# Pairwise products of embedding columns: every store cut into two halves of the samples, one from each of two DMA queues

**Profiler page.** One profiled execution on the slowest core, in us unless ns is written; L12 is line 12 of the kernel. 1 busy time (PEld: TensorE's weight loads), 2 busy tenths in 40 slices (PEclk: granted clock), 3 DMA queues, 4 the chain that ended last, 5 costly groups with the idle time before them and its releaser, 6 DMA issues.

```text
span 197.8 us, 231 instructions; the slowest of 8 cores (196.7 to 197.8 us)
## 1 busy us (share of the span) xinstructions
DVE 145.0 (73%) x127; POOL 0.2 (0%) x4
## 2 busy tenths in 40 slices
DVE  2999999999999999999999999999793000000000
POOL 0000000000000000000000000000000000000000
DMA  5999999999999999999999999999999999999897
GB/s 111 352 379 354 360 357 357 351 358 355 353 351 369 351 335 344 354 356 350 364 350 354 347 354 354 348 358 351 355 363 345 362 349 352 333 361 354 311 363 263
DMA packets 10674, 68.18 MB, mean 345 GB/s; under 512 B 1072, under 2 KB 3120, under 8 KB 5680
## 3 DMA queue, kind: packets, MB, share of 16 engines
q1 hardware_dynamic: 8912, 66.46, 95.3%
q10 hardware_dynamic: 1760, 1.70, 2.6%
HBM read 2.10 MB, written 66.06 MB: 345 GB/s over the span
## 4 chain that ended last, share of the span: by engine, by line
DMA 42%; DVE 33%; issue 0%; SPq 0%; DVEq 0%
DMA unit_dram<-products 40%; DVE products L166 33%; DMA x<-x_dram 2%; SPq L206 0%; SPq L205 0%; DVEq L176 0%
## 5 line engine op out<-in xcount | busy, mean ns | idle before, releaser
L166 DVE TENSOR_TENSOR products<-x 128x256 f32<-128x256 f32 (+4 forms) x127 | 145.0, 1225 | 5.1 <-DMA x<-x_dram 3.9
L246 POOL MEMSET const-bfloat16-1.0<- 128x1 bf16 x1 | 0.1, 101 | 0.0
L246 POOL MEMSET const-uint8-127<- 128x1 uint8 x1 | 0.1, 101 | 0.0
L246 POOL MEMSET const-float32-0.0<- 128x1 f32 x1 | 0.1, 98 | 0.2 <-issue 0.2
L246 POOL MEMSET const-float32-1.0<- 128x1 f32 x1 | 0.1, 98 | 0.0
## 6 DMA issues: line engine op xcount, KB each, us to landing
unit_dram<-products SPq DMA_DIRECT2D x10, 1312.0 KB, 7.7
unit_dram<-products SPq DMA_DIRECT2D x9, 1344.0 KB, 8.0
unit_dram<-products SPq DMA_DIRECT2D x8, 1376.0 KB, 7.9
unit_dram<-products SPq DMA_DIRECT2D x14, 512.0 KB, 9.4
unit_dram<-products SPq DMA_DIRECT2D x6, 1024.0 KB, 14.5
unit_dram<-products SPq DMA_DIRECT2D x2, 2048.0 KB, 19.3
unit_dram<-products SPq DMA_DIRECT2D x4, 992.0 KB, 5.4
unit_dram<-products SPq DMA_DIRECT2D x1, 3200.0 KB, 21.7
```

What stands on the lines that cost most here:

```text
L166: return nc.vector.tensor_tensor(out, in0, in1, MULT)
L246: nc = bacc.Bacc("TRN2", target_bir_lowering=False, num_devices=CORES)
```

**Starting point.**

| what | value |
|---|---|
| time, median of 3 runs | 199.4 us (198.6 to 199.55) |
| profiled execution | 199.09 us, span of its slowest core 197.8 us |
| spans of the eight cores | 196.7 to 197.8 us |
| VectorE busy | 145.0 us, 73% of the span, 127 instructions |
| DMA | 68.18 MB, mean 345 GB/s |
| chain that ended last | 42% DMA, 33% VectorE |

**Task.**

```python
F, D = (32, 64)
x = inputs.reshape(-1, F, D)                       # 2048 samples
xt = jnp.transpose(x, (0, 2, 1))
had = jnp.einsum('bhd,bmd->bhmd', xt, xt)
had = had.reshape(B, F, D, D)
iu, ju = jnp.triu_indices(D, k=1)
V = had[:, :, iu, ju]                              # 2016 products of each field
return V.reshape(B, -1)
```

**Change tried.** ScalarE gets a store loop of its own. For each store, SyncE issues samples 0 to 63 and ScalarE samples 64 to 127. Both add 16 to the same semaphore, so every wait for a store asks for 32 where it asked for 16. ScalarE's four later loads are now issued between its first stores.

```diff
+STORE_HALVES = 2
...
-        return 16 * len(range(slot, paced, IN_FLIGHT))
+        return 16 * STORE_HALVES * len(range(slot, paced, IN_FLIGHT))
...
         def act_program(act):
             for n in ACT_FIRST_LOADS:
                 load(act, n)
-            for pieces, n in ACT_LATER_LOADS:
-
-                act.wait_ge(piece_computed, pieces)
-                load(act, n)
+            computed = paced = 0
+            later_loads = dict(ACT_LATER_LOADS)
+            for u in range(PACED_FROM):
+                for c0, c1, _ in early_pieces(u):
+                    computed += 1
+                    act.wait_ge(piece_computed, computed)
+                    act.dma_start(out_drams[u][P // STORE_HALVES:, c0:c1],
+                                  products[u % BUFFERS][P // STORE_HALVES:, c0:c1]
+                                  ).then_inc(piece_stored[u % BUFFERS], 16)
+                    if computed in later_loads:
+                        load(act, later_loads[computed])
+            for u in range(PACED_FROM, len(UNITS)):
+                computed += 1
+                act.wait_ge(piece_computed, computed)
+                for c0, c1 in shares_of(u):
+                    slot = paced % IN_FLIGHT
+                    if paced >= IN_FLIGHT:
+
+                        act.wait_ge(slot_stored[slot], slot_count(slot, paced))
+                    act.dma_start(out_drams[u][P // STORE_HALVES:, c0:c1],
+                                  products[u % BUFFERS][P // STORE_HALVES:, c0:c1]
+                                  ).then_inc(slot_stored[slot], 16)
+                    paced += 1
...
-                    dve.wait_ge(piece_stored[u % BUFFERS], 16 * early_stores(u % BUFFERS, u))
+                    dve.wait_ge(piece_stored[u % BUFFERS], 16 * STORE_HALVES * early_stores(u % BUFFERS, u))
...
-                    sp.dma_start(out_drams[u][:, c0:c1],
-                                 products[u % BUFFERS][:, c0:c1]).then_inc(slot_stored[slot], 16)
+                    sp.dma_start(out_drams[u][:P // STORE_HALVES, c0:c1],
+                                 products[u % BUFFERS][:P // STORE_HALVES, c0:c1]
+                                 ).then_inc(slot_stored[slot], 16)
```

More of the change, by code:

```diff
@@ L195, in sp_program @@
                     sp.wait_ge(piece_computed, computed)
-                    sp.dma_start(out_drams[u][:, c0:c1],
-                                 products[u % BUFFERS][:, c0:c1]).then_inc(piece_stored[u % BUFFERS], 16)
+                    sp.dma_start(out_drams[u][:P // STORE_HALVES, c0:c1],
+                                 products[u % BUFFERS][:P // STORE_HALVES, c0:c1]
+                                 ).then_inc(piece_stored[u % BUFFERS], 16)
             for u in range(PACED_FROM, len(UNITS)):
@@ L205, in sp_program @@
                         sp.wait_ge(slot_stored[slot], slot_count(slot, paced))
-                    sp.dma_start(out_drams[u][:, c0:c1],
-                                 products[u % BUFFERS][:, c0:c1]).then_inc(slot_stored[slot], 16)
+                    sp.dma_start(out_drams[u][:P // STORE_HALVES, c0:c1],
+                                 products[u % BUFFERS][:P // STORE_HALVES, c0:c1]
+                                 ).then_inc(slot_stored[slot], 16)
                     paced += 1
             for b in range(BUFFERS):
-                sp.wait_ge(piece_stored[b], 16 * early_stores(b, PACED_FROM))
+                sp.wait_ge(piece_stored[b], 16 * STORE_HALVES * early_stores(b, PACED_FROM))
             for slot in range(IN_FLIGHT):
```

**Effect.** Change in run time: +13.5%.

The kernel became slower: 226.08 us (225.42 to 227.08) against 199.22 us before, a ratio of 1.135 (95% interval 1.133 to 1.138). The span of the profiled core rose from 197.8 to 224.1 us.

The account below looks back on a forecast made before the run. The prediction took DMA transfers, with engines at a share of about one, to bound the kernel; unchanged bytes and rates, a doubtful gain and mostly hidden completions summed to no real change: 198.9 us, range 195.5 to 202.0.

Parts of the forecast that it names:

- 66.06 MB written and 2.10 MB read at the same rates give the same 198 us span.: Whole span: the change moves no byte away and the same 16 engines stay the limit, so 198 us remains.
- as much being in flight as before: Store slots: each still waits for both halves of its store, so the amount in flight was to stay unchanged.
- Two queues at 367 GB/s, a possible gain of 7 us: Stores: if 367 against 352 GB/s at 10 to 20 us came from two queues, about 7 us would go; little weight.
- Completions as the way to slower, 202.2 us: Each engine: 59 more completion packets at 47 ns, none hidden, add 2.8 us; most expected hidden; slower overall had chance 0.28.
- The later loads behind stores, with slack: ACT queue: four later loads wait behind stores, but VectorE needs their tile 1 data only after nine units of tile 0.
- The tail, a few tenths of a us back: End of the kernel: engines run dry behind the last shares, and the change may give back a few tenths of a us.

**Why the prediction was wrong.**

**The main cause.** Stores that read only partitions 0 to 63 of SBUF, or only 64 to 127, got some 207 GB/s with all 16 engines busy; stores that reach over all 128 got 352. With both queues reading partitions 0 to 63 (samples 0 to 63 were written twice), and everything else as in the change, the kernel ran at 207 to 209 GB/s from 35 to 100 us and took 330.49 us. In the changed kernel itself, each half had the engines to itself for a moment: samples 64 to 127 at 207 to 209 GB/s between 80 and 82 us, samples 0 to 63 at 209 GB/s between 87.2 and 89 us. With the halves taken as even and odd samples, so that each store reaches over all partitions, the same two queues with as many stores of the same size took 201.05 us, against 226.08 us for the change and 199.22 us before it. With each store cut by columns, over all partitions, it was 202.43 us. With only the rows in DRAM alternating and the partitions in halves, it was 225.25 us. So 25.0 of the 26.9 us lost go back to which partitions a store reads in SBUF.

The Trainium skill's page "SBUF — State Buffer", section "Door 1: The DMA port swizzle", says that partitions 0 to 63 reach 8 of SBUF's 16 DMA ports, and gives about 218 GB/s for them. The 207 GB/s measured here are 5% under that figure and agree with it. The Trainium skill's page "SBUF — State Buffer", section "Can I just issue two DMAs to hit both halves?", has two such transfers only 6% faster together than one; here both halves in flight moved 341 to 345 GB/s between 20 and 60 us, far above 207, and the measurement decides.

**How 207 GB/s became 13.5%.** For 352 GB/s together, two halves that move evenly need 176 each, less than 207. Between 20 and 60 us, where both queues are full of unpaced stores, SyncE's moved 199 GB/s and ScalarE's 145: together 344, with neither above 207. Later the engines are divided less evenly. ScalarE's stores of 688 KB took 8.7 us to land and SyncE's 6.5, and a new share is issued only when both halves of the one two before have landed. The trace has the queue, the bytes, the start and the duration of every packet, so one can count how many engines work for each queue at a time. On the slowest core, in steps of 0.1 us, the steps from 60 us on with at least 13 busy engines divide as follows (a queue counts as alone when the other has less than half an engine):

| engines divided between the two queues | the change: share of the time from 60 us on, GB/s | even and odd samples: the same |
|---|---|---|
| up to 3:2 | 20%, 343 | 8%, 354 |
| 3:2 to 3:1 | 30%, 320 | 14%, 355 |
| more than 3:1, neither alone | 34%, 289 | 45%, 357 |
| one queue alone | 10%, 239 | 27%, 363 |

With even and odd samples the engines are divided even less evenly, and the rate doesn't fall. With the lower and upper 64 the rate falls as the division grows uneven. Against 352 GB/s, the second and third row of the change hold 14.4 us of loss, the lone halves 5.0 us, and stretches with fewer than 13 busy engines 5.1 us. The common waits have a part in it, but the runs don't show how large a part: with each queue pacing its own stores the median core took 210.4 us instead of 221.1 in the profiled run, though over four runs the slowest core took from 217 to 246 us.

**"66.06 MB written and 2.10 MB read at the same rates give the same 198 us span."** This is the step that failed. The bytes did stay the same (68.19 MB). The rates didn't: 304 GB/s in the mean against 345. I had read a DMA share of one as engines at their peak, and so the rate as a property of the engines. But the engines' share was 0.99 at 313 GB/s after the change and 1.00 at 208 GB/s with all reads from partitions 0 to 63. A slow packet counts as busy for as long as it takes: a packet of 11,008 bytes took 493 ns in the median before the change and 849 ns with all reads from partitions 0 to 63. The prediction also counted on as much being in flight as before; that did not help, since the two halves of it were not moved evenly.

**Two queues at 367 GB/s, a possible gain of 7 us.** Not there. With even and odd samples in two queues the rate from 100 to 140 us was 352 GB/s, that of one queue. So the higher rate before didn't come from the number of queues. It stood in the early stretch with loads in it; whether the loads made it, no run shows.

**Completions as the way to slower, 202.2 us.** I had priced 59 more completion packets per engine at 47 ns each, 2.8 us. That was the wrong mechanism for the change, and the price was too high: 1664 of the 1760 packets that the 47 ns come from carry 1 KB of data each, while the 4-byte completion packets took 9 ns in the median, which makes some 0.5 us. Against the 199.12 us of the kernel before beside them, twice the stores in two queues did cost 1.9 us with even and odd samples (201.05 us) and 3.3 us with halves by columns (202.43 us); that the 2.8 us lie near these is luck. The trace points elsewhere: with even and odd samples, between 75 and 80 us, SyncE's queue waited for ScalarE's half and the rate was 229 GB/s at a share of 0.59, which is 5 x (352 - 229)/352 = 1.7 us, nearly the 1.9 lost. That is a reading of the trace; no run took it apart from the completions.

**The later loads behind stores, with slack.** The four later loads of ScalarE's queue stood behind its stores, and the delay was to meet slack. This held: VectorE waited 3.7 us for loads after the change and 3.9 us before, all of it at the start.

**The tail, a few tenths of a us back.** Not there: in the last 4 us the rate was 197 GB/s at a share of 0.75, and 242 at 0.64 before. The last 38 us before the change were no plain fall either: between the 340 and the 228 GB/s stood 381 between 190 and 194 us.

**What to carry to other kernels.**

When a transfer is split, keep every part over all 128 partitions: cut by columns, or deal the partitions out in turn, but don't give one queue the lower and the other the upper 64. A DMA share of one says that the engines are occupied, not that they are at their rate; before splitting a DMA-bound stream, look at how long its packets take and what they read. No split of the stores was faster here than the kernel before; the two over all partitions cost 1.9 and 3.3 us. If two streams have separate limits, what keeps them even matters: waits common to both queues made the median core of this kernel slower, and separate ones made the slowest core's time vary.

**What the runs showed that I had not expected.**

Issuing a store of half the rows took longer, not less. The early stores' issues before the change and after it (ns, min/median/max):

```profile
L196 SPq DMA_DIRECT2D unit_dram<-products x25: 332/333/1242, 4.6 to 51.0; - x25
```
```profile
L217 SPq DMA_DIRECT2D unit_dram<-products x25: 466/1235/1980, 4.4 to 50.7; - x25
```

333 ns for 128 rows became 1235 ns for 64, in the median. With even and odd samples it was 553 ns, and with both queues reading partitions 0 to 63 it was 2418 ns. So the larger part goes with slow stores. The paced stores, of which few wait at a time, were issued in 467 ns after the change and in 471 ns with even and odd samples, both medians, so slow stores lengthen the issue only where many stores are queued; why, no run shows. It set the pace only in the run where SyncE issued both halves, where the engines were busy 0.79 of the time between 20 and 35 us.
